# Chunk 0's two weight slabs: from a casting software queue to ScalarE's queue and a cast on VectorE

## The chip, the cores and the metric

The kernel runs on the 8 cores of one Trainium2 chip. Each core has five engines: TensorE (PE in the profile), VectorE (DVE), ScalarE (ACT), GpSimd (POOL) and SyncE (SP), and 16 DMA engines that move data for all of them. The cores don't talk to each other: each computes 2048 of the 16384 tokens. The metric is the device time in microseconds of the slowest core.

## The reference, cut to what matters

```
q = x @ Wq.T + bq ; v = x @ Wv.T + bv           # 1024 -> 1024, the k part isn't used
cq, cv = haar_wavedec(q, 3), haar_wavedec(v, 3)  # along the tokens
prod = products of cq and cv by level, with weight_q, weight_v
out = haar_inverse(prod) @ W_out.T + b_out
x1 = layernorm(x + out)
h = silu(x1 @ Wg.T) * (x1 @ Wu.T)                # hidden 3072, int8-valued weights / 127
y = layernorm(x1 + h @ Wd.T)
```

The wavelet transform is linear and runs along the tokens, so the kernel applies it to x before the projections.

## The kernel before, in words

A core's 2048 tokens are 16 tiles of 128 tokens by 1024 features (512 KB in 32 bits). For each tile t, SyncE loads x into 32-bit SBUF (`x_load`, L251), VectorE casts it to bf16 (`cast`, L822), TensorE multiplies it by a 128x128 haar matrix, which transposes and transforms it (`haar_mm`, L388, 8 matmuls), and ScalarE evicts the two banks to `t_xh` (`haar_evict`, L636).

The projections go by blocks (c, u): c is a chunk of 128 output features, u a group of 512 tokens. The weights of chunk c are two slabs, `slabt(c, 0)` for q and `slabt(c, 1)` for v, each 128 by 1024, read from `wq` and `wv`. In HBM they are 32 bits, in SBUF bf16: `slab_load` (L284, L285) issues them on GpSimd's software queue, which casts on the way. The order of the first blocks is (0,0), (1,0), (0,1), (1,1). A block needs the haar products of its 4 token tiles. Block 0 is split in halves of 256 tokens (`proj_half`, L422), so that it can start on tiles 0 and 1; other blocks use `proj_part` (L402). After a block ScalarE scales q (`q_evict`, L646 to L652) and VectorE multiplies by v (`qv_product`). Then follow the inverse transform, the output projection (L430), the layernorm, gate and up (L518) and down (L525).

Everything is scheduled by hand: each engine has a program written in order, and waits on semaphores. TensorE's begins with 12 filler matmuls on a tile of ones (`keep_busy`, L378), haar tile 0, 5 fillers, haar tile 1, 6 fillers, the q half of block 0, haar tile 2, 5 fillers, the v half of block 0, haar tile 3, 5 fillers, the second q and v halves of block 0, haar tile 4, the q part of block 1, haar tile 5, the v part of block 1, and so on. SyncE issues the x loads of tiles 0 to 7 at once. GpSimd issues slab 0 (q, then v), builds constants for the haar matrix, issues slab 1, then waits for x tile 4 and issues slabs 2 to 7. ScalarE issues two small loads, `wfeat` (24 KB) and `bias` (8 KB), loads its function table, and evicts. VectorE builds the haar matrix and casts x tiles 0 to 3, computes small coefficients (`alphas`), and goes on to tile 4.

In the profile q1 is the queue of SyncE's transfers, q10 that of ScalarE's, and q0 GpSimd's software queue.

Of the kernel before, what the change touches and what calls it, by code (L numbers as in the profile page):

```python
# [61 lines left out]
def _build_nc():  # L62
# [20 lines left out]
    def at16(name, off, n):  # L83
        return nc.alloc_sbuf_tensor_at(name, [128, n], BF16, offset=BASE + off).ap()
# [13 lines left out]
    o_h = 1024  # L98
# [24 lines left out]
    pr = at16("t_p", o_t + 8192, 2 * 1024)  # L123
    haar = at16("t_haar", o_t + 12288, 128)
    ones = at16("t_ones", o_h + 65536, TG)
    assert o_t + 12288 + 256 <= AB
    h3 = h.rearrange("p (c t) -> p c t", t=1024)
    wd3 = wd.rearrange("p (c d) -> p c d", d=D)
# [46 lines left out]
    S = nc.alloc_semaphore  # L175
    s_memset = S("memset")
    s_ones = S("ones_tile")
    s_hdiag = S("haar_diagonals")
    s_haar = S("haar_matrix")
    s_warm = S("act_table_warm")  # L180
# [101 lines left out]
    def pool_prog(e):  # L282
        def slab_load(c):
            e.dma_start(out=slabt(c, 0), in_=wq_d[c]).then_inc(s_slab[2 * c], 16)  # L284
            e.dma_start(out=slabt(c, 1), in_=wv_d[c]).then_inc(s_slab[2 * c + 1], 16)  # L285

        def wo_load(kk):
            e.dma_start(out=wo[:, D * kk:D * (kk + 1)], in_=wo_d[kk]).then_inc(s_wo[kk], 16)

        def bias_add(t):  # L290
            e.wait_ge(s_x[t], 16)
            e.wait_ge(s_cast, t + 1)
            e.dma_start(out=xrt(t), in_=bout_d.to_broadcast([128, D]),
                        accum_op=ALU.add).then_inc(s_xb[t], 16)

        def wgu_load(j):
            w = wslot[j % 2]
            if j < 2:
                e.wait_ge(s_proj, (48, 60)[j])
            elif j in (NQ, NQ + 1):  # L300
                e.wait_ge(s_dn, 7 * 3 + (4, 6)[j - NQ])
            else:
                e.wait_ge(s_gu, _gu_done(j - 2, "Q4u"))
            e.dma_start(out=w[:, 0:3072], in_=wgu_d[j % NQ][:, 0:3072]).then_inc(s_wgu[j % 2], 16)  # L304
            if j >= 2:
                e.wait_ge(s_gu, _gu_done(j - 2, "N6u"))
            e.dma_start(out=w[:, 3072:4096], in_=wgu_d[j % NQ][:, 3072:4096]).then_inc(s_wgu[j % 2], 16)

        def rstd_pool(L):
            e.wait_ge(s_ag, L + 1)  # L310
            e.tensor_scalar(out=rs[:, L % 2:L % 2 + 1], in0=mv[:, 2 * (L % 2) + 1:2 * (L % 2) + 2], scalar1=EPS,
                            scalar2=None, op0=ALU.add).then_inc(s_rs, 1)
            e.wait_ge(s_rs, 2 * L + 1)
            e.tensor_tensor(out=rs[:, L % 2:L % 2 + 1], in0=rs[:, L % 2:L % 2 + 1], in1=cons[:, 2:3],
                            op=ALU.pow).then_inc(s_rs, 1)

        def down_residual(pair, i):
            t = 2 * pair + i
            out = ybt(NT + t)[:, TG * i:TG * (i + 1)]
            e.wait_ge(s_pc, 2 * pair + 1 + i)  # L320
            e.tensor_tensor(out=out, in0=out, in1=x1n[:, D * t + TG * i:D * t + TG * (i + 1)],  # L321
                            op=ALU.add).then_inc(s_dr, 1)

        slab_load(0)
        e.memset(cons[:, 0:1], EPS).then_inc(s_memset, 1)
        e.memset(cons[:, 2:3], -0.5).then_inc(s_half, 1)
        e.memset(haar[:, 64:128], 0.0).then_inc(s_hdiag, 1)
        for k in range(2):
            e.wait_ge(s_hdiag, 1 + k)
            e.affine_select(out=haar[:, 64:128], in_=haar[:, 64:128], pattern=[[-1, 64]], compare_op=ALU.not_equal,  # L330
                            fill=1.0 - 2.0 * k, base=-64 * k, channel_multiplier=1).then_inc(s_hdiag, 1)
        slab_load(1)
        e.wait_ge(s_x[4], 16)
        for c in range(2, NCH):
            slab_load(c)
        for kk in range(NCH):
            wo_load(kk)
        for t in range(10):
            bias_add(t)
        wgu_load(0)  # L340
        for t in range(10, NT):
            bias_add(t)
        wgu_load(1)
        e.wait_ge(s_half, 1)
        rstd_pool(11)

        def wd_load(q):
            e.wait_ge(s_wout, 2 * NT)
            e.wait_ge(s_x1, 11)
            e.dma_start(out=wd[:, 6 * D * q:6 * D * (q + 1)],  # L350
                        in_=wd_d[:, 6 * D * q:6 * D * (q + 1)]).then_inc(s_wd, 16)

        for j in range(2, 2 * NQ):
            if j == NQ:
                for pair in range(3):
                    down_residual(pair, 0)
                    down_residual(pair, 1)
                down_residual(3, 0)
            elif j == NQ + 1:
                down_residual(3, 1)  # L360
            wgu_load(j)
            if j in (2, 3):
                wd_load(2 * (j - 2))
                wd_load(2 * (j - 2) + 1)
            elif j in (4, 6, 8, 10):
                rstd_pool(10 + j // 2)
            elif j == NQ + 1:
                rstd_pool(NT + 6)
            elif j == NQ + 2:
                rstd_pool(NT + 7)  # L370
        for pair in range(4, 8):
            down_residual(pair, 0)
            down_residual(pair, 1)

    def tensor_prog(e):
# [16 lines left out]
        def proj_part(b, si):  # L392
            c, u = BLOCKS[b]
            e.wait_ge(s_hev, 8 * (u + 1))
            e.wait_ge(s_slab[2 * c + si], 16)
            if b >= 2:
                if si == 0:
                    e.wait_ge(s_q, 4 * (b - 1))
                else:
                    e.wait_ge(s_pv, 2 * (b - 1))  # L400
            for kk in range(8):
                mm = e.matmul(pb[2 * (b % 2) + si], slabt(c, si)[:, 128 * kk:128 * (kk + 1)],  # L402
                              xh[:, u // 2, kk, TG * (u % 2):TG * (u % 2 + 1)],
                              start=(kk == 0), stop=(kk == 7))
            mm.then_inc(s_proj, 1)
# [5 lines left out]
        def proj_half(b, i, si):  # L411
            c, u = BLOCKS[b]
            cols = slice(256 * i, 256 * (i + 1))
            e.wait_ge(s_hev, 8 * u + 4 * (i + 1))
            e.wait_ge(s_slab[2 * c + si], 16)
            if b >= 2 and i == 0:
                if si == 0:
                    e.wait_ge(s_q, 4 * (b - 1))
                else:
                    e.wait_ge(s_pv, 2 * (b - 1))  # L420
            for kk in range(8):
                mm = e.matmul(pb[2 * (b % 2) + si][:, cols], slabt(c, si)[:, 128 * kk:128 * (kk + 1)],  # L422
                              xh[:, 0, kk, TG * u + 256 * i:TG * u + 256 * (i + 1)],
                              start=(kk == 0), stop=(kk == 7), skip_group_check=True)
            if i == 1:
                mm.then_inc(s_proj, 1)
# [204 lines left out]
    def scalar_prog(e):  # L631
# [30 lines left out]

        e.dma_start(out=wfeat, in_=wfeat_d).then_inc(s_wfeat, 16)
        e.dma_start(out=bias, in_=biasp_d).then_inc(s_bias, 16)
        e.wait_ge(s_memset, 1)
        e.activation(out=cons[:, 1:2], in_=cons[:, 0:1], func=AF.Copy, bias=0.0, scale=1.0).then_inc(s_warm, 1)
        for t in range(4):
# [149 lines left out]
    def vector_prog(e):  # L817
        def cast(t):
            e.wait_ge(s_x[t], 16)
            if t >= 4:  # L820
                e.wait_ge(s_hm, 2 * (t - 3))
            e.tensor_copy(xbft(t), xrt(t)).then_inc(s_cast, 1)  # L822
# [237 lines left out]
        def haar_matrix():  # L1060
            sq = a1[:, 0:2, :]
            e.wait_ge(s_hdiag, 3)
            e.tensor_tensor(out=sq[:, 0], in0=haar[:, 64:128], in1=haar[:, 64:128], op=ALU.mult).then_inc(s_haar, 1)
            e.wait_ge(s_haar, 1)
            e.tensor_tensor(out=haar[:, 32:64], in0=sq[:, 0, 0:32], in1=sq[:, 0, 32:64],
                            op=ALU.subtract).then_inc(s_haar, 1)
            e.wait_ge(s_haar, 2)
            e.tensor_tensor(out=sq[:, 1, 0:32], in0=haar[:, 32:64], in1=haar[:, 32:64], op=ALU.mult).then_inc(s_haar, 1)
            e.wait_ge(s_haar, 3)
            e.tensor_tensor(out=haar[:, 0:16], in0=sq[:, 1, 0:16], in1=sq[:, 1, 16:32], op=ALU.add).then_inc(s_haar, 1)  # L1070
            e.tensor_tensor(out=haar[:, 16:32], in0=sq[:, 1, 0:16], in1=sq[:, 1, 16:32],
                            op=ALU.subtract).then_inc(s_haar, 1)

        e.memset(ones, 1.0).then_inc(s_ones, 1)
        haar_matrix()
        for t in range(4):
            cast(t)
        alphas()
        cast(4)
        cast(5)  # L1080
# [237 lines left out]
```

## Time and profile before

| what | value |
|---|---|
| median of 3 runs | 636.99 us (636.26 to 637.07) |
| the profiled execution, its own time | 635.86 us |
| its span, slowest core (core 7) | 634.3 us |
| spans of the 8 cores | 633.1 to 634.3 us |
| TensorE busy | 621.2 us, 98% |
| VectorE, ScalarE, GpSimd busy | 486.3, 251.4 and 87.1 us |
| software queue | 13248 packets, 46.14 MB |
| SyncE's queue | 21648 packets, 20.98 MB |
| ScalarE's queue | 288 packets, 0.03 MB |

All times within the execution count from the start of the span. "idle" in a row is the time in which that engine stood still just before, and the name behind the arrow is what ended it. The time of a transfer runs from its issue to its landing, which is when its semaphore reaches 16.

### The profile page before, as it was taken

Reading aid. Unit: us, or ns where it says so; the run is one execution under the profiler, and the core shown is the slowest. Engines: PE = TensorE matmul, PEld = TensorE weight load, DVE = VectorE, ACT = ScalarE, POOL = GpSimd, SP = SyncE. Lnnn points to the kernel's source line nnn. Section 1 sums busy time; section 2 is a strip of 40 time slices with the busy share of each in tenths; the row PEclk is TensorE's granted clock in tenths of the full one; section 3 lists DMA queues with packets and bytes.
Section 4 is the critical chain, followed back from the end, with each engine's and each line's share of the span. In section 5 each row is a group of like instructions: output and inputs, shape, how many; then the busy total and the mean of one; then the engine's idle time right before and its main releaser. Section 6 shows DMA issues by size and latency. Waiting matters only on the chain.

```text
span 634.3 us, 10311 instructions; the slowest of 8 cores (633.1 to 634.3 us)
## 1 busy us (share of the span) xinstructions
PE 621.2 (98%) x3005; PEld 287.2 (45%) x3005; DVE 486.3 (77%) x775; ACT 251.4 (40%) x544; POOL 87.1 (14%) x131
## 2 busy tenths in 40 slices
PE   7999999999999999999999999999999999999995
PEld 3655544444444444444444444444444444444443
DVE  2365556576897888988999996888787788799954
ACT  2545521313015554555553111255546556521212
POOL 2750000400001111011001111221100100011101
PEclk9999999999999999999999999999999999999999
DMA  8999997595102933213207030413321231000211
GB/s 189 225 237 222 163 148 115 128 163 112 31 1 97 372 130 132 68 67 108 92 2 133 1 133 39 162 67 113 124 97 67 84 117 67 2 0 39 96 67 67
DMA packets 35239, 67.82 MB, mean 107 GB/s; under 512 B 19184, under 2 KB 19184, under 8 KB 34672
## 3 DMA queue, kind: packets, MB, share of 16 engines
q0 software_dynamic: 13248, 46.14, 29.2%
q1 hardware_dynamic: 21648, 20.98, 11.8%
q8 instruction: 26, 0.43, 0.3%
q14 instruction: 29, 0.24, 0.1%
q10 hardware_dynamic: 288, 0.03, 0.0%
HBM read 45.12 MB, written 8.39 MB: 84 GB/s over the span
## 4 chain that ended last, share of the span: by engine, by line
PE 94%; DMA 3%; DVE 1%; issue 1%; SPq 0%; ACT 0%; DVEq 0%; POOL 0%; ACTq 0%; POOLq 0%
PE pb L518 46%; PE pb L525 21%; PE pb L402 16%; PE pb L430 9%; DMA t_xr<-xn 3%; PE pb L422 1%; PE pb L388 1%; DMA t_w<-wgu 1%; SPq L251 0%; DVE t_w L909 0%; DVE t_w L905 0%; ACT t_yb L763 0%; DVE t_bst L872 0%; DVE t_xbf L822 0%; DVE t_yb L982 0%
## 5 line engine op out<-in xcount | busy, mean ns | idle before, releaser
L518 PE MATMUL pb<-t_x1T,t_w 128*128 128x512 bf16 x768 | 174.2, 379 | 1.1 <-DVE t_w L909 0.9
L518 PEld LDWEIGHTS pb<-t_x1T,t_w 128*128 128x128 bf16 x768 | 74.8, 98 | 92.6 <-issue 3.4
L402 PE MATMUL pb<-t_xh,t_slab 128*128 128x512 bf16 x464 | 102.4, 379 | 0.0
L525 PE MATMUL pb<-t_wd,t_h 128*128 128x512 bf16 x384 | 85.6, 379 | 0.0
L730 ACT ACTIVATE t_sg<-pb 128x512 f32<-128x512 f32 x96 | 57.3, 597 | 30.1 <-DVE pb L1037 30.1
L402 PEld LDWEIGHTS pb<-t_xh,t_slab 128*128 128x128 bf16 x464 | 45.1, 98 | 53.1
L518 PE MATMUL pb<-t_tx,t_w 128*128 128x512 bf16 x288 | 66.1, 379 | 0.4 <-issue 0.2
L518 PE MATMUL pb<-t_x1n,t_w 128*128 128x512 bf16 x288 | 66.1, 379 | 0.0
L525 PE MATMUL pb<-t_tf,t_hs 128*128 128x512 bf16 (+1 forms) x300 | 65.1, 370 | 0.1
L525 PEld LDWEIGHTS pb<-t_wd,t_h 128*128 128x128 bf16 x384 | 37.4, 98 | 45.5 <-issue 0.7
L430 PE MATMUL pb<-t_wo,t_mix 128*128 128x512 bf16 x256 | 56.6, 379 | 0.0
L657 ACT ACTIVATE t_rs<-t_mv,t_cons 128x1 f32<-128x1 f32 x25 | 7.4, 296 | 111.5 <-DVE t_mv L877 111.5
L304 POOL DMA_DIRECT2D t_w<-wgu x24 | 13.4, 559 | 272.3 <-PE pb L518 175.7
L525 PEld LDWEIGHTS pb<-t_tf,t_hs 128*128 128x128 bf16 x300 | 29.1, 98 | 33.9 <-issue 2.0
L321 POOL TENSOR_TENSOR t_yb<-t_yb,t_x1n 128x512 f32<-128x512 f32 x16 | 21.6, 1351 | 162.8 <-ACT t_yb L749 162.8
L518 PEld LDWEIGHTS pb<-t_tx,t_w 128*128 128x128 bf16 x288 | 27.8, 98 | 35.6 <-issue 3.0
L845 DVE SCALAR_TENSOR_TENSOR t_p<-pb,t_bv,t_q 128x64 bf16<-128x64 f32 x32 | 9.1, 283 | 45.1 <-PE pb L402 28.6
L518 PEld LDWEIGHTS pb<-t_x1n,t_w 128*128 128x128 bf16 x288 | 28.1, 98 | 34.1 <-issue 0.7
L723 ACT ACTIVATE pb<-pb 128x512 f32<-128x512 f32 x48 | 28.0, 583 | 31.1 <-PE pb L518 27.7
L430 PEld LDWEIGHTS pb<-t_wo,t_mix 128*128 128x128 bf16 x256 | 25.1, 98 | 30.2
L1037 DVE TENSOR_TENSOR pb<-pb,t_pt 128x512 f32<-128x512 f32 x48 | 32.0, 694 | 4.7 <-PE pb L518 4.7
L1050 DVE TENSOR_TENSOR t_h<-pb,t_sg 128x512 bf16<-128x512 f32 x48 | 32.7, 682 | 0.4
(91 smaller groups left out, 731.3 us busy)
## 6 DMA issues: line engine op xcount, KB each, us to landing
t_w<-wgu POOLq DMA_DIRECT2D x24, 768.0 KB, 4.5
t_xr<-xn SPq DMA_DIRECT2D x16, 512.0 KB, 13.6
t_xr<-bout POOLq DMA_DIRECT2D x16, 512.0 KB, 47.1
y<-t_yb SPq DMA_DIRECT2D x15, 512.0 KB, 2.8
t_w<-wgu POOLq DMA_DIRECT2D x24, 256.0 KB, 3.6
t_wd<-wd POOLq DMA_DIRECT2D x4, 1536.0 KB, 10.0
t_slab<-wq POOLq DMA_DIRECT2D x8, 256.0 KB, 13.2
t_slab<-wv POOLq DMA_DIRECT2D x8, 256.0 KB, 15.8
```

The costliest lines, as they stand in the source:

```text
L304: e.dma_start(out=w[:, 0:3072], in_=wgu_d[j % NQ][:, 0:3072]).then_inc(s_wgu[j % 2], 16)
L321: e.tensor_tensor(out=out, in0=out, in1=x1n[:, D * t + TG * i:D * t + TG * (i + 1)], op=ALU.add).then_inc(s_dr, 1)
L402: mm = e.matmul(pb[2 * (b % 2) + si], slabt(c, si)[:, 128 * kk:128 * (kk + 1)], xh[:, u // 2, kk, TG * (u % 2):TG * (u % 2 + 1)], start=(k ...
L430: mm = e.matmul(pb[_wout_bank(t, n)], mix[:, kk * TOK + 128 * t:kk * TOK + 128 * (t + 1)], wo[:, D * kk + TG * n:D * kk + TG * (n + 1)], s ...
L518: mm = e.matmul(pb[bank], w[:, 128 * kk:128 * (kk + 1)], x[:, kk, :], start=(opens and kk == 0), stop=(kk == 3), skip_group_check=True)
L525: mm = e.matmul(out, left[:, c], right[:, c], start=(opens and c == 0), stop=(c == NK - 1), skip_group_check=True)
L657: e.activation(out=rs[:, L % 2:L % 2 + 1], in_=mv[:, 2 * (L % 2) + 1:2 * (L % 2) + 2], func=AF.Ln, bias=cons[:, 0:1], scale=1.0).then_inc( ...
L723: e.activation(out=pb[GU_D[u]], in_=pb[GU_C[u]], func=AF.Copy, bias=0.0, scale=-1.0).then_inc(s_z, 1)
L730: e.activation(out=sg[i], in_=pb[bank], func=AF.Silu, bias=0.0, scale=S_DEQ).then_inc(s_silu, 1)
L845: e.scalar_tensor_tensor(out=dst[:, :, 0:16], in0=vsrc[:, :, 0:16], scalar=bv8[:, c:c + 1], in1=qsrc[:, :, 0:16], op0=ALU.add, op1=ALU.mul ...
L1037: e.tensor_tensor(out=bank, in0=bank, in1=part(j, 2 + 2 * (i // 2) + 1 - i % 2), op=ALU.subtract).then_inc(s_fin, 1)
L1050: e.tensor_tensor(out=h[:, hc * 1024 + gi * TG:hc * 1024 + (gi + 1) * TG], in0=up, in1=sg[i], op=ALU.mult).then_inc(s_h, 1)
```

## The change

Slab 0 (chunk 0's q and v weights) no longer goes through the software queue. ScalarE issues two plain 32-bit transfers, behind those of `wfeat` and `bias`, into a new tile `t_slab32` (it lies in space that `t_mix` uses later), and VectorE casts each half to the place that it had before. In VectorE's program the two casts stand before and behind the cast of x tile 2. TensorE's waits on slab 0 become waits on these casts. Slabs 1 to 7 stay where they were.

```diff
+    slab32 = at32("t_slab32", o_h + 65536 + 16384, 2 * 1024)
+    s_slab32 = [S(f"slab32_{i}") for i in range(2)]
+    s_scast = S("slab_cast")
...
-        slab_load(0)
         e.memset(cons[:, 0:1], EPS).then_inc(s_memset, 1)
...
         def proj_part(b, si):
-            e.wait_ge(s_slab[2 * c + si], 16)
+            if c == 0:
+                e.wait_ge(s_scast, 2)
+            else:
+                e.wait_ge(s_slab[2 * c + si], 16)
...
         def proj_half(b, i, si):
-            e.wait_ge(s_slab[2 * c + si], 16)
+            if c == 0:
+                e.wait_ge(s_scast, 1 + si)
+            else:
+                e.wait_ge(s_slab[2 * c + si], 16)
...
         e.dma_start(out=bias, in_=biasp_d).then_inc(s_bias, 16)
+        for si, src in enumerate((wq_d, wv_d)):
+            e.dma_start(out=slab32[:, 1024 * si:1024 * (si + 1)], in_=src[0]).then_inc(s_slab32[si], 16)
...
+        def slab_cast(si):
+            e.wait_ge(s_slab32[si], 16)
+            e.tensor_copy(slabt(0, si), slab32[:, 1024 * si:1024 * (si + 1)]).then_inc(s_scast, 1)
+
         haar_matrix()
-        for t in range(4):
-            cast(t)
+        cast(0)
+        cast(1)
+        slab_cast(0)
+        cast(2)
+        slab_cast(1)
+        cast(3)
         alphas()
```

VectorE at the start of its program, before; `t_xbf` is the bf16 copy of an x tile, and xload0 to xload3 are the landings of x tiles 0 to 3:

```order
L822 CAST t_xbf_58<-t_xr_54 128x1024 [waits xload0]
L822 CAST t_xbf_58<-t_xr_54 128x1024 [waits xload1]
L822 CAST t_xbf_58<-t_xr_54 128x1024 [waits xload2]
L822 CAST t_xbf_58<-t_xr_54 128x1024 [waits xload3]
L827 SCALAR_TENSOR_TENSOR t_alpha_46<-t_wfeat_45 128x8 [waits wfeat_load]
```

And now, in the same place; slab32_0 and slab32_1 are the landings of the q and the v slab:

```order
L832 CAST t_xbf_58<-t_xr_54 128x1024 [waits xload0]
L832 CAST t_xbf_58<-t_xr_54 128x1024 [waits xload1]
L1087 CAST t_slab_63<-t_slab32_81 128x1024 [waits slab32_0]
L832 CAST t_xbf_58<-t_xr_54 128x1024 [waits xload2]
L1087 CAST t_slab_63<-t_slab32_81 128x1024 [waits slab32_1]
L832 CAST t_xbf_58<-t_xr_54 128x1024 [waits xload3]
L837 SCALAR_TENSOR_TENSOR t_alpha_46<-t_wfeat_45 128x8 [waits wfeat_load]
```

The casts of x tiles 2 and 3 now each stand behind a slab cast and its wait.

GpSimd at the start of its program, before; `t_slab` rows are slab loads, in the order chunk 0, 1, 2:

```order
L284 DMA t_slab_63<-wq 128x1024
L285 DMA t_slab_63<-wv 128x1024
L325 MEMSET t_cons_43 128x1
L326 MEMSET t_cons_43 128x1
L327 MEMSET t_haar_79 128x64
L330 AFFINE_SELECT t_haar_79<-t_haar_79 128x64 [waits haar_diagonals] x2
L284 DMA t_slab_63<-wq 128x1024
L285 DMA t_slab_63<-wv 128x1024
L284 DMA t_slab_63<-wq 128x1024 [waits xload4]
```

And now:

```order
L327 MEMSET t_cons_43 128x1
L328 MEMSET t_cons_43 128x1
L329 MEMSET t_haar_79 128x64
L332 AFFINE_SELECT t_haar_79<-t_haar_79 128x64 [waits haar_diagonals] x2
L287 DMA t_slab_63<-wq 128x1024
L288 DMA t_slab_63<-wv 128x1024
L287 DMA t_slab_63<-wq 128x1024 [waits xload4]
```

The first slab on the software queue is now that of chunk 1, and nothing but the constants stands before it. On TensorE no row has moved.

## Rows read from the trace of the kernel before

**Rows 1.** The page, chain that ended last, share of the span by engine.

```profile
PE 94%; DMA 3%; DVE 1%; issue 1%; SPq 0%; ACT 0%; DVEq 0%; POOL 0%; ACTq 0%; POOLq 0%
```

**Rows 2.** Waits of TensorE from 30 us on: us in total, times, longest.

```profile
PE pb L518 <- DVE t_w L909: 0.9, 1, 0.9
```

**Rows 3.** The chain in order of time, 0 to 60: start us, us, what.

```profile
3.54 16.13 DMA t_xr<-xn
...
23.11 0.40 issue
...
33.72 13.81 PE pb L402 x64
```

**Rows 4.** Timeline of TensorE, 0 to 24: start us, us, operation [idle before].

```profile
1.87 5.28 PE L378 MATMUL pb<-t_ones 128*128 128x512 bf16 x12 [1.87 <-DVE t_ones L1074]
...
10.23 1.46 PE L378 MATMUL pb<-t_ones 128*128 128x512 bf16 x6
12.56 1.03 PE L422 MATMUL pb<-t_xh,t_slab 128*128 128x256 bf16 x8 [0.88 <-DMA t_slab<-wq]
...
15.60 1.03 PE L422 MATMUL pb<-t_xh,t_slab 128*128 128x256 bf16 x8 [0.27 <-DMA t_slab<-wv]
16.69 0.61 PE L388 MATMUL pb<-t_haar,t_xbf 128*128 128x128 bf16 x8
17.13 1.24 PE L378 MATMUL pb<-t_ones 128*128 128x512 bf16 x5
18.51 1.91 PE L422 MATMUL pb<-t_xh,t_slab 128*128 128x256 bf16 x16
20.77 0.61 PE L388 MATMUL pb<-t_haar,t_xbf 128*128 128x128 bf16 x8 [0.36 <-DVE t_xbf L822]
```

**Rows 5.** Timeline of VectorE, 0 to 24: casts of x tiles 1, 3, 4.

```profile
8.94 0.69 DVE L822 CAST t_xbf<-t_xr 128x1024 bf16<-128x1024 f32 x1 [0.86 <-DMA t_xr<-xn]
...
15.74 0.69 DVE L822 CAST t_xbf<-t_xr 128x1024 bf16<-128x1024 f32 x1 [2.35 <-DMA t_xr<-xn]
...
19.83 0.69 DVE L822 CAST t_xbf<-t_xr 128x1024 bf16<-128x1024 f32 x1 [2.79 <-DMA t_xr<-xn]
```

**Rows 6.** Queues in windows 0:7 (first row), 0:9 (three), 9:18 (two), 16:18, 21:23.

```profile
q0 software_dynamic: 1, 0.00, 0.2%
...
q1 hardware_dynamic: 329, 1.22, 52.9%
q0 software_dynamic: 54, 0.11, 8.4%
q10 hardware_dynamic: 288, 0.03, 2.8%
...
q1 hardware_dynamic: 374, 1.38, 52.9%
q0 software_dynamic: 370, 0.68, 49.6%
...
DMA packets 137, 0.39 MB, mean 197 GB/s; under 512 B 8, under 2 KB 8, under 8 KB 137
...
DMA packets 225, 0.77 MB, mean 387 GB/s; under 512 B 32, under 2 KB 32, under 8 KB 225
```

**Rows 7.** Timeline at the start: issues of transfers on ScalarE and GpSimd.

```profile
1.50 0.46 ACTq L664 DMA_DIRECT2D t_bias<-biasp  x1
1.56 0.71 POOL L284 DMA_DIRECT2D t_slab<-wq  x1 [0.87 <-POOLq L63]
...
4.10 0.55 POOL L284 DMA_DIRECT2D t_slab<-wq  x1 [0.20 <-issue]
```

**Rows 8.** Transfers issued in 0 to 2: KB, us from issue to landing.

```profile
t_slab<-wq POOLq DMA_DIRECT2D x1, 256.0 KB, 10.9
...
t_bias<-biasp ACTq DMA_DIRECT2D x1, 8.0 KB, 7.5
```

**Rows 9.** Window 626 to 634: length; busy PE, PEld, DVE, ACT, POOL; PEclk, DMA, GB/s.

```profile
626.00:634.00 8.00, 1.96 (x18) 1.51 (x16) 3.92 (x10) 2.52 (x7) 0.00 (x0) 0.87 0.34 131
```

## Prediction

> **What bounds the kernel now.** I read the page first, then the list of what TensorE waited for, then the chain that ended last, and only then the start, engine by engine and queue by queue. Differences under 0.2% (1.3 us) are what a measurement of this kernel can't tell from no change.
>
> TensorE holds 94% of the chain, transfers 3% [rows 1]. After the start TensorE waits for another engine once, 0.9 us [rows 2]. The chain puts 16.13 us on loads of x that end at 19.67; from 23.51 on it runs on TensorE without a break [rows 3]. So whatever moves the start of that unbroken stretch moves the end by as much, and the whole change lies ahead of it. The question is when the haar products of token tiles 3, 4 and 5 start, and what stands before them.
>
> In order, TensorE has the filler after haar tile 1 at 10.23, the first projection half of block 0 at 12.56 (after 0.88 for slab wq of chunk 0), the v half at 15.60 (after 0.27 for slab wv), haar tile 3 at 16.69, filler, the second halves of block 0 from 18.51 to 20.42, haar tile 4 at 20.77 [rows 4], and haar tile 5 where the chain's wait of 0.40 ends, 23.51 [rows 3]. VectorE's casts tell when an x tile landed, since each stands at the end of a wait: tile 1 at 8.94, tile 3 at 15.74, tile 4 at 19.83, 0.69 a cast [rows 5]. So all of this is paced by transfers: in 9 to 18 the two big queues together took 102.5% of the sixteen engines' time [rows 6].
>
> **How the queues share the DMA engines.** The small queue, q10 (ScalarE's), is the key. It carries wfeat and bias in two transfers and 288 packets [rows 6], so a transfer over 128 partitions is 144 packets. bias is 8 KB, issued at 1.50 [rows 7], and could be over at once, yet it lands 7.5 us later [rows 8], at 9.0, with x tile 1 (cast at 8.94): one packet of q10 goes out for one of x. In 9 to 18 the software queue moves 370 packets and SyncE's 374 [rows 6]. So each queue with work gets an equal number of packets, and a casting packet costs the engines about what a plain one does (shares 49.6% and 52.9%).
>
> The Trainium skill says the same in "DMA: Bandwidth & Descriptors" (Queues, rings and completion order): each DMA engine goes round the queues that have work. It adds that an engine drains some 9 to 17 descriptors of one queue before it switches; bias landing only with x tile 1 doesn't look like it. A rule for kernel authors on the same page speaks against this change: spreading transfers over issuing engines buys no bandwidth.
>
> **The change part by part.**
>
> Removed: two casting transfers on the software queue, issued from 1.56 [rows 7]; one packet of q0 had gone out by 7.0, 54 by 9.0 [rows 6]. Up to the slab of chunk 1 GpSimd has 1.23 us less before it. The haar matrix is ready sooner; nobody waits for that, as haar tile 0 waits for its x. Worth 0.
>
> Added on ScalarE: two issues of about 0.46 each behind wfeat and bias [rows 7], done near 2.9, in the shade of the wait for x. Worth 0; without that cover 0.9.
>
> Slab 0's service: it now stands behind wfeat and bias, and so starts near 9 where the software queue started near 7. That is 2 us later, not sooner. The bytes read are the same.
>
> Slab 1's service: issued at 4.10 before [rows 7], now at 2.9. The software queue's start lag was 1.56 to about 7, 5.4 us, so its first packet is due near 8.3 (between 7 and 9.5). Before, slab 1 stood behind slab 0; now it has a queue of its own and a third share from the start. This is what costs: x tiles 2 and 3 compete with two slab streams where there was one.
>
> Landings. Totals of q0 and q1 are 383 packets by 9.0 (2.7 transfers of 144) and 383 + 744 = 1127 by 18 (7.8), 83 per us [rows 6]. How much later a landing is: x tile 3 is the fourth of q1, 576 packets; q1 had 329 at 9.0 and made 41.6 per us, so 14.9, and its cast came at 15.74. Tile 4, 720 packets, passes at 18.4 and was cast at 19.83. So 0.9 to 1.4; I take 1.3.
> - x tile 2 and slab wq: three x, one slab 0 and 1.2 of slab 1 are 5.2 transfers, or 749 packets, reached at 13.4; landing 14.6 (wq before: 12.5).
> - x tile 3 and slab wv: four x, two of slab 0 and two of slab 1 are 8, or 1152 packets, reached at 18.3; landing 19.5 (before 15.7 and 15.5).
> - x tile 4 is the ninth transfer, 1.5 us on: 21.0 (before 19.8). x tile 5 is the tenth, as before, so it lands as before.
>
> VectorE: two casts more. No row shows a cast of a slab; those of x have its shape and types, 0.69 each [rows 5]. From below the two cost 0 (both beside idle TensorE), from above 1.4. The first (14.7 to 15.4) ends in time that TensorE idles anyway. The second is on the path, since TensorE now waits for the cast where it waited for the landing: I take 0.7, and 0.1 for its semaphore. The cast of x tile 3 is queued behind it (20.3 to 21.0), and TensorE does the v half in between.
>
> TensorE's sum: wv lands at 19.5, the v half starts at 20.35. Haar tile 3 came 1.09 after that start (15.60 to 16.69), so it comes at 21.45 against 16.69: +4.75. Between there and haar tile 5 the trace has three waits which vanish, since what ended them is now early enough: 0.14 (filler 17.13 + 1.24 = 18.37, halves at 18.51), 0.36 before tile 4 [rows 4] and 0.40 before tile 5 [rows 3]. 4.75 - 0.90 = +3.85 us. Nothing behind gives it back, since TensorE doesn't wait there.
>
> What is late next: GpSimd waits for x tile 4 before slabs 2 to 7, so they go out near 21.3. With the 10.9 us from issue to landing that slab 0 had [rows 8] that is 32.2; the long stretch of L402 that reads them first started at 33.72 [rows 3] and moves to 37.6 itself. Worth 0.
>
> The unknown is the rate with three queues. Nearly alone, x moved 225 packets in 21 to 23 (112 per us); 16 to 18, the slowest two us, had 137 (68 per us) [rows 6]. The 769 packets from 383 to 1152 then take 6.9 or 11.3 us, not 9.3: a shift of +1.5 or +5.9. I stay with 83, because two of the three streams are what they were.
>
> The profiled execution took 635.86 us for a span of 634.3; it would take 639.7. The median of the runs, 636.99, is 1.1 above it, and so the forecast is **640.8 us**.
>
> **The rivals.**
>
> *The clock falls in the new gap.* The filler after haar tile 1 ends at 11.69. TensorE would idle from there to 15.4, 3.7 us where there was 0.88, and again 2 us before 20.35. For: in 626 to 634 TensorE is busy 1.96 us and the granted clock averages 0.87 [rows 9], so about 2.1 us of the 8 went at the lower of its two levels, from near 632 on, some 4 us after the last work. At the start twelve fillers took 5.28 us, 0.44 each, against 0.24 in the six at 10.23 [rows 4]: 1.2 GHz against 2.4. Against: the gap of 0.88 cost nothing. If the low level begins with the work at 15.4 and lasts 5.3 us, as at the start, most of the loss falls in the second gap: +0.6. If it lies on the work after 20.35: 5.3 / 2 = +2.65. So 641.4 to 643.5, say 642.5.
>
> *The DMA engines do better than counted.* Three queues keep them fuller, up to the 112 per us above: a shift of +1.5 to +2.5, about 638.9.
>
> *Turns of several descriptors.* If bias and wfeat went out in one turn each, slab 0 would start near 4.5, and its wv be in before x tile 3. But tile 3 is still the eighth transfer; the v half is out of the way, and haar tile 3 follows its cast at about 20.4: +2.8, 639.8. For it speaks no row; against it, bias at 9.0. By the page's second rule named above this is how it would go.
>
> *The other side, not slower.* One mechanism: slab 1, alone on the software queue, starts so late that it is out of the way of x tile 3. Then six transfers stand before tile 3 and wv, as before; they land at 15.5 to 15.7, the cast puts 0.8 on the path, haar tile 3 comes at 17.5, and the 5.9 us of work up to haar tile 5 end at 23.4 against 23.51: no change, 636.9. For: the software queue has lagged 5.4 us once. Against: it would have to lag 11. It decides from where slab 1 has under half a transfer out when tile 3 lands. A gain is bounded by tile 5, the tenth transfer in any case: at most the 0.36 and 0.40, so 636.2.
>
> **How the numbers follow.** Equal shares, +3.85 (own range 639.7 to 642): 0.58. Clock: 0.24. Better rate: 0.06. Turns: 0.04. Slab 1 late: 0.07. A gain: 0.01. The first four are slower by more than 0.2%; I take 0.02 off for what I may have overlooked: slower 0.90, same 0.07, faster 0.03. The range runs from 638.4 (near the rate's bound) to 643.4 (the clock's dear end).
>
> **What would show it.** After: ScalarE's queue has 1.05 MB more and the software queue 0.52 MB less; wq and wv land near 14.6 and 19.5; VectorE casts x tile 3 near 20.3; TensorE waits for the slab casts, some 3.7 and 2 us; haar tile 4 stands near 25 with no wait before tile 5. I am wrong if wv lands before 17, if slab 1 has no packet before 12, or if projections behind 20 take twice their time.

## The result and the profile after

The changed kernel takes 639.97 us, median of 5 runs (639.37 to 640.44), against 636.93 us for the kernel before (5 runs). That is +3.04 us; the ratio is 1.005 with a 95% interval of 1.0039 to 1.0061. The profiled execution took 639.37 us, 3.51 more than the one of before (635.86), and its span is 637.8 us, 3.5 more. The forecast was 640.8.

The page after has, by queue:

```profile
q0 software_dynamic: 12960, 45.62, 28.5%
q1 hardware_dynamic: 21648, 20.98, 11.5%
q10 hardware_dynamic: 576, 1.08, 0.7%
```

q10, ScalarE's queue, has gone from 288 packets to 576 and from 0.03 to 1.08 MB, and q0 has lost 0.52 MB. The change does what it says. The chain is still TensorE's (94%), and its 3% of a transfer is now a slab, not x. The page's chain by engine:

```profile
PE 94%; DMA 3%; DVE 1%; issue 0%; ACT 0%; ACTq 0%; DVEq 0%; POOL 0%; POOLq 0%
```

The chain in order of time (start us, us, what), on core 2, the slowest now:

```profile
2.47 17.36 DMA t_slab<-wv
...
19.92 0.70 DVE t_slab L1087
...
20.76 1.03 PE pb L430 x8
```

Where before it went from a load of x into the cast of x tile 4 [rows 3], it now goes from the v slab, issued at 2.47 and landed at 19.83, through its cast into the v half of block 0.

TensorE's timeline after (start us, us, operation, idle before), to be held against [rows 4]; L430 is now `proj_half`, L390 the haar product:

```profile
11.19 1.46 PE L380 MATMUL pb<-t_ones 128*128 128x512 bf16 x6
16.26 1.03 PE L430 MATMUL pb<-t_xh,t_slab 128*128 128x256 bf16 x8 [3.61 <-DVE t_slab L1087]
...
20.76 1.03 PE L430 MATMUL pb<-t_xh,t_slab 128*128 128x256 bf16 x8 [1.94 <-DVE t_slab L1087]
21.63 0.61 PE L390 MATMUL pb<-t_haar,t_xbf 128*128 128x128 bf16 x8
...
25.19 0.61 PE L390 MATMUL pb<-t_haar,t_xbf 128*128 128x128 bf16 x8
...
27.36 0.61 PE L390 MATMUL pb<-t_haar,t_xbf 128*128 128x128 bf16 x8
```

The two waits for the slab are 3.61 and 1.94, where there were 0.88 and 0.27. The three products at 21.63, 25.19 and 27.36 are haar tiles 3, 4 and 5. The last two have no wait ahead of them any more, and haar tile 5 is 3.85 later than the 23.51 of before. This compares two cores, each the slowest of its trace. On the same core the shift of haar tile 5 is 3.4 on core 2 (23.92 to 27.36) and 3.5 on core 7 (23.51 to 26.97); over the eight it is 2.4 to 4.2.

The queues in 9 to 18 after, on core 2 (packets, MB, share of the engines), against [rows 6]:

```profile
DMA packets 778, 2.33 MB, mean 259 GB/s; under 512 B 89, under 2 KB 89, under 8 KB 778
...
q10 hardware_dynamic: 238, 0.84, 36.1%
q1 hardware_dynamic: 276, 1.00, 35.2%
q0 software_dynamic: 264, 0.49, 33.0%
```

This is the row that explains the result. The engines move about as many packets as before (778 against 744), but x, which had half of them, has about a third: 276 in place of 374. On the other seven cores x has 261 to 316 packets in these 9 us, the software queue 258 to 270 and ScalarE's queue 216 to 243: three shares of about a third, ScalarE's always the smallest.

### The profile page after: what moved, and what is told of

It is laid out like the page before. It is cut to its first block, busy times and chain, and to the rows that moved or that the text cites. A ratio compares the mean times of both kernels' runs of the same rounds, so it can differ in the third digit from the quotient of the medians.

```text
span 637.8 us, 10315 instructions; the slowest of 8 cores (635.4 to 637.8 us)
## 1 busy us (share of the span) xinstructions
PE 620.5 (97%) x3005; PEld 287.7 (45%) x3005; DVE 487.5 (76%) x777; ACT 250.5 (39%) x544; POOL 84.7 (13%) x129
## 3 DMA queue, kind: packets, MB, share of 16 engines
q10 hardware_dynamic: 576, 1.08, 0.7%
## 4 chain that ended last, share of the span: by engine, by line
PE 94%; DMA 3%; DVE 1%; issue 0%; ACT 0%; ACTq 0%; DVEq 0%; POOL 0%; POOLq 0%
PE pb L526 46%; PE pb L533 21%; PE pb L407 16%; PE pb L438 9%; DMA t_slab<-wv 3%; PE pb L430 2%; PE pb L390 1%; DMA t_w<-wgu 1%; DVE t_w L919 0%; DVE t_w L915 0%; PE pb L380 0%; ACT t_yb L773 0%; DVE t_bst L882 0%; DVE t_yb L992 0%; DVE t_slab L1087 0%
## 5 line engine op out<-in xcount | busy, mean ns | idle before, releaser
L307 POOL DMA_DIRECT2D t_w<-wgu x24 | 13.4, 559 | 272.4 <-PE pb L526 175.2
## 6 DMA issues: line engine op xcount, KB each, us to landing
t_slab<-wq POOLq DMA_DIRECT2D x7, 256.0 KB, 13.4
```

## The experiments

Seven kernels. The theory: from about 8 us on three streams share the engines equally, where there were two, and so the slab and the x tile that TensorE needs next are pushed back by a stream that it doesn't need yet. (A stream is a queue with transfers under way.) The rivals: the cast and its place on VectorE; ScalarE's queue, in which slab 0 stands behind wfeat and bias; the lower clock in the new gaps.

### Only the cast (e1_sw_plain)

```diff
+        for si, src in enumerate((wq_d, wv_d)):   # in GpSimd's program, where slab_load(0) was
+            e.dma_start(out=slab32[:, 1024 * si:1024 * (si + 1)], in_=src[0]).then_inc(s_slab32[si], 16)
```
and the same two lines go from ScalarE's program.

> Slab 0 stays on the software queue in its old place, ahead of slab 1, but is read in 32 bits and cast by VectorE, in the order of the changed kernel. So only the cast is left of the change. Theory (equal shares between queues is what costs, the cast is a small part): wq and wv land as before, near 12.5 and 15.5; the v half starts some 0.8 us late, and the waits of 0.14, 0.36 and 0.40 ahead of haar tile 5 take it up: within +0.4 us of the kernel before, 636.9 to 637.3. Rival (the casts and their place on VectorE are the cost): +2 to +3 us, 639 to 640.

Measured: ratio 0.9998 (0.9988 to 1.0007), no change. TensorE waits for the slab casts, but the waits behind take it up. In the timeline of core 4:

```profile
18.03 1.03 PE L432 MATMUL pb<-t_xh,t_slab 128*128 128x256 bf16 x8 [0.68 <-DVE t_slab L1087]
...
25.35 0.61 PE L392 MATMUL pb<-t_haar,t_xbf 128*128 128x128 bf16 x8 [0.55 <-DVE t_xbf L832]
```

Haar tile 5 still waits 0.55 for its x tile, so 0.55 more of lateness ahead of it would be free here. So the casts and their order on VectorE, by themselves, are not the cost. A plain packet on the software queue costs what a casting one does: in 9 to 18 q0 moves 383 packets for 50.2% of the engines and q1 386 for 50.6%.

### Slab 1 held back (e2_hold_slab1, e5_hold_x1)

```diff
+        e.wait_ge(s_x[2], 16)      # e5: s_x[1]
         slab_load(1)
         e.wait_ge(s_x[4], 16)
```

> The changed kernel, but GpSimd waits for x tile 2 before it issues slab 1, so slab 1 can't compete with x tile 3 and slab wv. Theory (equal shares): x tile 3 and wv are again behind six transfers and land near 15.7; the cast adds 0.8, the later waits take it up: -0.3 to +0.5 us against the kernel before, 636.6 to 637.5. Rival (ScalarE's queue is served late behind wfeat and bias, slab 1 doesn't matter): wv still lands near 19, +2.5 to +3, 639.5. If slab 1 then comes too late for block 1, TensorE waits for t_slab at L407 instead; that would show as its own wait.

Measured: 1.0023 (1.0012 to 1.0035), +1.5 us. Half of the loss goes, not all. The v half on core 4 starts at 17.81, and slab 1 is late instead, as TensorE's timeline shows:

```profile
17.81 1.03 PE L431 MATMUL pb<-t_xh,t_slab 128*128 128x256 bf16 x8 [1.04 <-DVE t_slab L1088]
...
24.04 1.89 PE L408 MATMUL pb<-t_xh,t_slab 128*128 128x512 bf16 x8 [1.18 <-DMA t_slab<-wq]
...
26.60 1.89 PE L408 MATMUL pb<-t_xh,t_slab 128*128 128x512 bf16 x8 [0.23 <-DMA t_slab<-wv]
```

The number expected (at most +0.5) was missed: I had named the wait for slab 1 as a possibility and not counted it. It is 1.41 us here. The mechanism holds: without slab 1 the v half starts at 16.1 to 18.3 over the cores, against 19.0 to 20.8 in the changed kernel.

> The changed kernel, but GpSimd waits for x tile 1 before it issues slab 1. With the 3 to 5 us of start lag that the software queue had, slab 1's first packets leave near 12 to 13, between those of the changed kernel (8) and of the one that waited for x tile 2 (15). Theory (equal shares; slab 1 either takes packets from wv and x tile 3, or is late itself): wv lands near 17, the cast of x tile 3 starts near 18, and TensorE waits less for t_slab at L407: +1 to +2 us against the kernel before, 637.7 to 638.7, and no better than the wait for x tile 2. Rival (an early slab 1 is enough, wv isn't pushed): 637.0 or less.

Measured: 1.0021 (1.001 to 1.0032), +1.3 us, as the theory has it, though slab 1's first packet left between 14.0 and 14.5 and not at 12 to 13. The time can't be told from that of e2. On the slowest core slab 1 no longer makes TensorE wait, and haar tile 5 waits for x again:

```profile
17.06 1.03 PE L431 MATMUL pb<-t_xh,t_slab 128*128 128x256 bf16 x8 [0.76 <-DVE t_slab L1088]
...
24.28 0.61 PE L391 MATMUL pb<-t_haar,t_xbf 128*128 128x128 bf16 x8 [0.45 <-DVE t_xbf L833]
```

Both stand between the two kernels: holding slab 1 back trades its own lateness against that of slab 0 and x tile 3, and neither wait point gets it all back.

### Slab 0 ahead of wfeat and bias (e3_slab_first)

```diff
+        for si, src in enumerate((wq_d, wv_d)):
+            e.dma_start(out=slab32[...], in_=src[0]).then_inc(s_slab32[si], 16)
         e.dma_start(out=wfeat, in_=wfeat_d).then_inc(s_wfeat, 16)
         e.dma_start(out=bias, in_=biasp_d).then_inc(s_bias, 16)
```
and the same two lines go from behind them.

> The changed kernel with slab 0's two transfers ahead of wfeat and bias on ScalarE's queue. Theory (equal shares): slab 0 starts near 2.5 and lands by 10, but x tile 3 is still the eighth transfer and lands at 19 to 19.8; only the v half and its cast leave the path, 1.0 us: +2.0 to +2.6 us against the kernel before, 639.0 to 639.6, and TensorE keeps working in 9 to 18, so no low clock there. Rival (standing behind wfeat and bias is the main cost): back to the kernel before or better, 636 to 637.

Measured: 1.0027 (1.0016 to 1.0039), +1.7 us, a bit less than the theory's +2.0 to +2.6 and far from the rival's none. VectorE's casts on core 2, the slowest:

```profile
13.29 0.69 DVE L832 CAST t_xbf<-t_xr 128x1024 bf16<-128x1024 f32 x1 [4.66 <-DMA t_xr<-xn]
13.90 0.68 DVE L1087 CAST t_slab<-t_slab 128x1024 bf16<-128x1024 f32 x1
17.00 0.69 DVE L832 CAST t_xbf<-t_xr 128x1024 bf16<-128x1024 f32 x1 [2.41 <-DMA t_xr<-xn]
17.61 0.69 DVE L1087 CAST t_slab<-t_slab 128x1024 bf16<-128x1024 f32 x1
19.58 0.69 DVE L832 CAST t_xbf<-t_xr 128x1024 bf16<-128x1024 f32 x1 [1.29 <-DMA t_xr<-xn]
```

Both slab casts now start without a wait, so the slabs are in early. But x tile 1 is cast at 13.29, not 9 to 10, since slab 0 took its packets, and x tile 3 is still only cast at 19.58, as the eighth transfer. So with slab 0 first in ScalarE's queue some 1.3 us of the loss go: on core 2 the v half and its cast leave the path, and x tile 3 stays. That TensorE would keep working at the full clock was wrong: it waited 2.20 for x tile 1, and in 8 to 12 the granted clock there averages 0.60. Nor is x tile 3 what holds every core. On core 7 its cast is over at 19.82 and haar tile 3 starts at 21.16; there the late x tile 1 (cast at 13.10) and the low clock behind it (0.53 in 8 to 12, 0.50 in 12 to 16) set the time. How the remaining 1.7 us divide between x tile 3, x tile 1 and the clock isn't shown.

### More filler, so that the clock stays up (e4_filler)

```diff
-        keep_busy(6)
+        keep_busy(19)
...
         haar_mm(2)
-        keep_busy(5)
+        keep_busy(12)
```

Seven of eight cores of the changed kernel show the lower level in the gap, as core 5 does here (window; length; busy of PE, PEld, DVE, ACT, POOL; granted clock):

```profile
12.00:16.00 4.00, 0.50 (x3) 0.40 (x4) 1.29 (x2) 0.00 (x0) 0.00 (x0) 0.77 0.97 263
16.00:20.00 4.00, 4.00 (x20) 2.21 (x18) 0.79 (x2) 1.09 (x2) 0.00 (x0) 0.50 1.05 312
20.00:22.00 2.00, 2.00 (x18) 1.63 (x18) 1.89 (x8) 0.08 (x1) 1.23 (x3) 0.75 0.96 346
```

0.50 is 1.2 GHz. TensorE had been idle for 3.85 us before 15.50 on that core. On core 2, the slowest, an idle time of 3.61 didn't bring it down.

> The changed kernel with 13 more filler matmuls behind haar tile 1 and 7 more behind haar tile 2, which fill the two new gaps of TensorE, so the clock shouldn't fall in 12 to 22. Theory (transfers set the times, the low clock of 3.4 to 6.8 us that seven cores showed lies beside waits): same as the changed kernel within 0.5 us, 639.5 to 640.0. Rival (the low clock is a part of the cost): 0.6 to 2 us faster than the changed kernel, 638 to 639.3.

Measured: 1.0043 (1.0028 to 1.0058), +2.7 us. The gaps are mostly filled and the clock is up in them on seven cores (core 3 still idles 2.14 us, and its clock is 0.61 in 16 to 20); the first two windows on core 2 of this kernel:

```profile
12.00:16.00 4.00, 4.00 (x23) 1.89 (x21) 0.24 (x1) 1.09 (x2) 0.00 (x0) 1.00 1.01 266
16.00:20.00 4.00, 3.79 (x28) 2.23 (x27) 1.05 (x2) 1.08 (x2) 0.00 (x0) 1.00 1.02 297
```

The interval overlaps that of the changed kernel (1.0039 to 1.0061), so on the slowest core's time the low clock can't be told from no cost: the ratios differ by 0.0007, give or take 0.0019 with both intervals, and so a cost of up to about 1.6 us isn't excluded. This matters, because core 2 at the full clock is special to the profiled execution (mean granted clock 0.998). In the other four executions of the changed kernel the slowest core shows 0.992 to 0.995, and their times are 639.6 to 640.4, not 639.4. With the filler the slowest cores show 0.996 to 0.998, and the loss is still 2.7 us. That the low clock does cost a core something can be read off: from the start of the v half to that of the second halves the changed kernel takes 2.69 us on core 2 (20.76 to 23.45), where the clock is full, and 4.06 on core 7, from this row on, where it is at half:

```profile
18.99 1.73 PE L430 MATMUL pb<-t_xh,t_slab 128*128 128x256 bf16 x8 [2.33 <-DVE t_slab L1087]
...
21.37 1.84 PE L380 MATMUL pb<-t_ones 128*128 128x512 bf16 x5
23.05 1.91 PE L430 MATMUL pb<-t_xh,t_slab 128*128 128x256 bf16 x16
```

So core 7 lost 1.4 us to the clock. But its v slab had landed early (its cast starts at 18.15, that of core 2 at 19.92), so it is still not the slowest core.

### Two streams without the software queue (e7_both_hw), and slab 1 as the third stream (e8_slab1_hw)

```diff
 e7, GpSimd:
-        slab_load(1)
 e7, ScalarE:
+        for si, src in enumerate((wq_d[0], wv_d[0], wq_d[1], wv_d[1])):
+            e.dma_start(out=slab32[...], in_=src).then_inc(s_slab32[si], 16)
 e7, VectorE, behind slab_cast(0), cast(2), slab_cast(1), cast(3), alphas():
         cast(4)
+        slab_cast(2)
         cast(5)
+        slab_cast(3)
...
 e8: slab_load(0) on GpSimd as in the kernel before, slab_load(1) not; ScalarE issues wq_d[1], wv_d[1];
     VectorE: cast(0) to cast(3), alphas(), slab_cast(0), cast(4), slab_cast(1), cast(5)
```

> Slabs 0 and 1 both go in 32 bits through ScalarE's queue, one behind the other, and are cast by VectorE (slab 1's casts stand behind those of x tiles 4 and 5). So at the start there are two streams, as in the kernel before, but no software queue. Theory (the third stream costs; ScalarE's queue and the casts cost little by themselves): wv lands near 16, haar tile 3 comes near 18 and haar tile 5 near 24: +0.2 to +0.7 us, 636.9 to 637.5. Rival (ScalarE's queue itself or the casts cost): +2 us or more.

Measured: 1.0012 (1.0003 to 1.0022), +0.8 us, a little above what was expected. There are 0.5 MB of slabs more to write in 32 bits, and twice as many casts as in the changed kernel, and still most of its loss is gone. In 9 to 18 there are only two queues:

```profile
q1 hardware_dynamic: 357, 1.31, 52.9%
q10 hardware_dynamic: 362, 1.31, 44.6%
```

> The other way round: slab 0 as in the kernel before (software queue, cast on the way, no cast of VectorE), but slab 1 goes in 32 bits through ScalarE's queue and is cast by VectorE ahead of x tiles 4 and 5. Slab 0 is untouched, only a third stream is there. Theory (the third stream costs, whosever it is): wv lands near 18.5, x tile 3 near 19.5, haar tile 3 starts near 20.4: +2.3 to +3 us, 639.1 to 639.8. Rival (slab 0's route, its late start or its cast cost): within 0.5 us of the kernel before.

Measured: 1.0041 (1.0025 to 1.0057), +2.6 us, as the theory has it. Slab 0 goes the old way, with no cast of VectorE, and yet TensorE waits for it nearly as in the changed kernel (waits of TensorE on core 4: us in total, times, longest):

```profile
PE pb L430 <- DMA t_slab<-wq: 2.5, 1, 2.5
...
PE pb L430 <- DMA t_slab<-wv: 1.8, 1, 1.8
```

The same core's queues in 9 to 18, again with about a third for each:

```profile
q1 hardware_dynamic: 301, 1.11, 38.4%
q0 software_dynamic: 236, 0.43, 32.3%
q10 hardware_dynamic: 253, 0.90, 30.4%
```

Not all of the +2.6 is the stream's. On core 4, the slowest of e8's profiled execution, the clock is at the lower level behind the v half (window; length; busy of PE, PEld, DVE, ACT, POOL; granted clock 0.50):

```profile
22.00:24.00 2.00, 2.00 (x7) 0.70 (x6) 2.00 (x4) 1.02 (x2) 1.84 (x3) 0.50 0.67 272
```

Its haar tile 3 starts at 21.45 and haar tile 4 at 26.40, 4.95 us, where core 2 of the changed kernel takes 3.56 at full clock (21.63 to 25.19): 1.4 us. Haar tile 3 itself starts at 19.5 to 20.8 on the other seven cores, where the theory had 20.4 and the kernel before has 16.3 to 17.0. The one execution of e8 whose slowest core shows a mean granted clock of 0.999 took 638.85, +1.8.

e7 and e8 together show the cause. What costs is the third stream, whosever it is: moving slab 0 to ScalarE's queue costs little if slab 1 goes with it, and most of the loss is back if slab 1 alone goes there. Whether it is the number of streams or the order of the loads these runs can't tell apart: in each of them the third stream is slab 1 running beside slab 0, where it used to wait behind it.

No kernel of these is faster than the kernel before.

## Why the prediction held, point by point

- *What bounds the kernel.* Right in the main. The shift of haar tile 5 comes back in the spans: 3.4 and +3.9 on core 2 (633.9 to 637.8), and over the cores 2.4 to 4.2 and +2.1 to +4.1. But on core 7 it is 3.5 and only +2.5 (634.3 to 636.8). "Nothing behind gives it back" passed over the wait of 0.9 at L518 [rows 2]: in the changed kernel it is 0.3 on that core.
- *Equal shares.* Right in its main use: 276, 264 and 238 packets. ScalarE's share is not quite as large as the other two (27% to 32% of the packets over the cores).
- *Slab 0 starts near 9.* This step missed. By 9.0 q10 had moved 331 packets, 43 beyond the 288 of wfeat and bias, so slab 0 had started near 7, no later than on the software queue. The prediction took the landing of bias for the moment at which the queue turns to its next transfer. Bias landed at 10.0 here (issued at 1.51, 8.5 us), when slab 0 had long begun. The forecast of the landing hardly suffered: wv was expected at 19.5 and landed at 19.83 on core 2, since its packets then came a little slower than a full third, and since the delay between count and landing (taken as 1.3) was longer. By 18.0 q10 had moved 569 of its 576 packets, by 19.0 575, and the last came by 19.5: a landing waits for the last few packets.
- *The software queue's lag for slab 1.* Issued at 2.42, not 2.9; 8 packets by 9.0, for a first one expected near 8.3 (3 by 8.5). Right.
- *The casts.* 0.69 each, as taken. The one of wv is on the path in the changed kernel; e1 shows that alone it is free.
- *TensorE's sum.* Forecast +3.85 on the start of haar tile 5. Measured 3.5 on core 7, on which the sum was made, and 2.4 to 4.2 over the cores. One term mis-sized for core 7 is the landing of wv, near 18.1 there and not 19.5; 1.4 us of low clock made up for it. The other is the way from the v half to haar tile 5: the forecast had 7.0 us (20.35 to 27.36), and core 2 takes 6.6 at full clock (20.76 to 27.36), as the vanishing waits hold more than 0.90. That core 2 starts haar tile 5 at 27.36, just as forecast, is luck: its v half is 0.4 later, and the way from there 0.4 shorter. The median moved by 3.04.
- *Small slips in the working.* 13.4 + 1.3 is 14.7, not 14.6 (wq landed at 15.3 on core 2), and one transfer at 83 packets per us is 1.7 us, not 1.5. Neither enters the +3.85.
- *ScalarE's two issues.* Expected done near 2.9, at 0.46 each. The second took 0.94, and the table load started at 3.50; it was still hidden, as ScalarE then idled 3.40 us.
- *The clock as a rival.* Half right. It fell on seven cores, after gaps of 2.3 to 4.5 us, which I had given one chance in four. But on four of them the slow stretch was over before the v half, and on a fifth it ended in the wait for it, as its low end (+0.6) had it, and the core that decides the profiled execution showed no low clock. The loss is there without it: +3.5 in that execution, and +2.7 with the filler of e4. How much it adds in the other executions, whose slowest cores do show it, isn't shown; e4 leaves room for up to about 1.6 us.
- *Not slower.* Needed slab 1 to start after 14. It started near 8. Forcing it late (e2) gives +1.5 and not none, since slab 1 is then late itself: this rival's price was too low.
- *Turns of several descriptors.* x tile 3 as the eighth transfer, with the v half out of its way, is what e3 built. Haar tile 3 there starts at 20.52 on core 2, against the 20.4 worked out for it; the time was 638.7, not 639.8. The queue's own packets give no sign of such turns: by 4.0 q10 had moved 56 packets beside 85 of x, 3.5 and 5.3 for each of the 16 engines on average, less than one of the turns that this rival needs.

The Trainium skill's rule in "DMA: Bandwidth & Descriptors" (Rules for kernel authors), that spreading transfers over issuing engines doesn't help bandwidth, agrees with these runs: 744 packets in 9 us from two large queues before, 778 from three after. (Packets are compared and not MB, since a casting packet brings half the bytes: 370 of them 0.68 MB, 374 of x 1.38 MB [rows 6].)

## What to carry to other kernels

Where transfers pace the start, as here, an idle queue isn't free room: each queue with work took about an equal number of packets (276, 264 and 238), so the third took from the transfer that was needed next and gave to one that wasn't. Before moving a load to another queue, count the transfers that then stand before each deadline, those of the queue left behind too, since what was queued second there now runs first. If a load has to move, move what was behind it along, so that the number of streams stays the same: that took the loss from 3.0 us to 0.8 (e7).

## What was not expected of the hardware

- What several us at the lower clock cost a core depended on where they lay: 1.4 us where they lay on the work after the last wait (core 7 of the changed kernel, core 4 of e8), 0.4 on core 5 (v half 20.15, second halves 23.25, against 2.69 at full clock), and nothing that can be seen on core 3, where the slow work was over before the v half and TensorE still waited 0.55 for the slab.
- Holding back a transfer on the software queue costs its start lag each time, not only at the start of the program. In e5 slab 1 was issued at 9.54 and its first packet went between 14.0 and 14.5; in e2, issued at 13.66, none had gone by 18.5 and 8 by 19.0. That is about 5 us, as in the kernel before (1.56 to about 7). TensorE's first use of slab 1 was at 21.94 without a wait in e5, and at 24.04 after a wait of 1.2 us in e2.
